# Selective scan and LUT feed-forward on eight cores: weight planes built for pairs of tiles

## The chip, the cores and the metric

The kernel runs on the 8 cores of one Trainium2 chip. Each core computes 256 of the 2048 tokens (batch `core // 2`, half `core % 2`) and shares nothing with the others. The metric is the device time of the slowest core, in microseconds.

## The reference, cut to what matters

```
# x (4,512,512), ctx (4,512,256); z = layernorm(x), used as (b, channel 512, token 512)
xin = in_proj_w @ ctx^T                         # 512 channels x 512 tokens
u   = silu(causal_conv4(xin) + conv_b)          # 4 taps per channel
dt_lo, B, C = split(x_proj_w @ u, 16, 16, 16)
delta = softplus(dt_proj_w @ dt_lo + dt_b)
for n in range(16):                             # "states"
    h_n[t] = exp(delta*A_n)[t] * h_n[t-1] + (delta*u)[t] * B_n[t]
y = sum_n h_n * C_n + D*u
x = x + (y * silu(z))^T
# feed-forward; every weight is a 16-entry table looked up by a 4-bit index
gate, up, down = lut[gate_idx], lut[up_idx], lut[down_idx]   # 1376x512, 1376x512, 512x1376
x = x + (silu(n @ gate^T) * (n @ up^T)) @ down^T             # n = layernorm(x)
```

## The kernel before, in words

A core scans all 512 tokens of its window (the second core of a batch needs the first half for the state; the first core has zeros there, masked by `keep`) and keeps 256. The 512 channels are ET = 4 tiles `et` of 128 partitions. The engines' programs are written out by hand, each in order, with semaphores between them.

**Setup.** TensorE projects, ScalarE copies to `xpad`. The convolution of channel tiles 0 and 1 is four matmuls each by diagonal matrices (`conv_diag`), that of tiles 2 and 3 four instructions each on VectorE. ScalarE makes tanh, VectorE `u` (`take`). TensorE makes `xdbl`, ScalarE copies it, TensorE multiplies by `dt`, ScalarE makes `delta` (Softplus) and, with another table, the decays. VectorE makes `du` = delta x u and the first state's `h` from `du` and the first row of B, which came back from DRAM, repeated over the partitions (`b_rows`). GpSimd normalises the gate (`norm_gate`).

**Scan.** For state n, ScalarE writes exp(delta A_n) of each channel tile into one of three banks (`decay`), GpSimd writes du x B_n into one of four `h` buffers (`state(n)`, L321), VectorE runs four scans (L704), TensorE transposes the last 256 tokens (`turn`, L935), ScalarE multiplies them by C_n (`weigh`, L441), and a DMA of GpSimd's queue that adds on the way adds them to `acc_d` or `z_t` (`add`, L332, L336).

**Decoding beside it.** The weights of the feed-forward come as int32 indices in NS = 28 tiles of 1024 (two of 768) columns. For a tile s, SyncE loads the indices into both halves of the partitions (`load_idx`), ScalarE turns each into a code 2^index of 16 bits (`cast`, L415), VectorE makes four planes by shift and mask (`planes`, L639), and TensorE multiplies pieces of each plane, read as fp8, by `table`: 2 parts of 16 matmuls (L860). Each part is a unit in one of three banks; ScalarE copies it to `w_gu` or `wd` (`copy_units`, L408). `SCAN_STEPS` says how many tiles are decoded after each state, one or two, each in one go. `state(n)` waits until the planes made after the scans of n-2 are there, so that GpSimd works beside the scans. The last five tiles of `down` are decoded in the feed-forward part by selections on VectorE (`select`, L751) from lines of ScalarE (`line`, L528).

**End of the scan.** GpSimd merges the sums (`merge`), VectorE adds the last state, gates, adds x, takes the statistics (L797, L799) and normalises to `xn`. TensorE transposes, ScalarE and VectorE split into `xt_hi` and `xt_lo` (L820), then 11 steps of gate and up (L980) run, with the down products (L989) four steps behind. Each step's activations are split on VectorE (`gate`, `low_h`).

Of the kernel before, what the change touches and what calls it, by code (L numbers as in the profile page):

```python
# [30 lines left out]
P = 128  # L31
# [5 lines left out]
def mamba_ffn(nc, ctx_t, x_gate, x_own, win_t, conv_w, conv_b, xproj_t, dt_t, dt_b, a_log, d_skip, lut_rep, shape_c,  # L37
# [28 lines left out]
    PLANES = 4  # L66
    PASSES = 2 * PLANES
# [15 lines left out]
    def unit_no(s):  # L83
        return 2 * s
# [4 lines left out]
    with ctx:  # L89
# [21 lines left out]
        halves = sb("halves", [P, 2 * ET + 1])  # L111
        cb_half, d_half, keep_half = halves[:, 0:ET], halves[:, ET:2 * ET], halves[:, 2 * ET:2 * ET + 1]
# [22 lines left out]
        nsc = sb("nsc", [P, 3, TT])  # L135

# [34 lines left out]

        with ExitStack() as decoding:
            plane = sb("plane", [P, 2, PLANES, KG * P], U16, stack=decoding)
            xg_sb = sb("xg_sb", [P, ST, HID], stack=decoding)
            sb("beside_planes", [P, PLANES * KG * P - ST * HID], stack=decoding)
            idx_in = sb("idx_in", [P, 2, KG * P], I32, stack=decoding)
            idx_s = sb("idx_s", [P, 2, KG * P], U16, stack=decoding)
# [11 lines left out]
        names = """warm_ready cw_loaded cb_loaded vec_loaded consts_loaded lut_loaded xg_loaded proj_loaded  # L189
            x_loaded  # L190
            idxd_loaded half_ready halves_ready proj_half pad_zero setup_act diag_ready skip_diag nega_ready b_first lut_step table_ready xp_ready xpad_ready v_ready
            vh_ready u_ready xdbl_ready xdbl_copied dt_ready delta_ready du_ready db_block ctt_ready ct_ready ud_ready ud_copied zstat zpow zn_ready ztanh_ready
            gz_ready gzt_ready gz_copied b_stored idx_cast planes_ready unit_ready unit_copied db_done dec_done scan_done
            ht_ready yp_ready y_even y_odd merged accd_done x1_ready fin_stat npow xn_ready xnt_ready xhi_ready
# [4 lines left out]
        idx_loaded = [sem(f"idx_loaded{i}") for i in range(2)]  # L199
        in_loaded = [sem(f"in_loaded{k}") for k in range(KM)]  # L200
        conv_step = [sem(f"conv_step{i}") for i in range(2)]
        b_loaded = [sem(f"b_loaded{i}") for i in range(2)]
# [7 lines left out]
        U_ORDER = (2, 3, 0, 1)  # L210
        V_COUNT = {2: 1, 3: 2, 0: 4, 1: 6}
# [3 lines left out]
        GATING = 2  # L215
# [6 lines left out]
        IN_SCAN = 2  # L222
# [5 lines left out]
        def early(n):  # L228
            return max(0, SCAN_STEPS[n + 1] - SCAN_STEPS[n] - 1)

# [863 lines left out]
```

## Time and profile before

| | us |
|---|---|
| runs | 223.07, 224.66, 249.65 (median 224.66) |
| profiled execution, whole | 223.03 |
| its span on the slowest core (core 4) | 221.2 |
| spans of all cores | 215.9 to 221.2 |
| busy: TensorE, VectorE, ScalarE, GpSimd | 202.2, 194.6, 166.7, 102.1 |
| setup: last take of `u` ends; copy of `xdbl` starts; last delta ends | 22.3; 23.79; 29.4 |
| landing of 512 KB of indices; of a 512 KB load of B | 5.3; 7.7 |

The span runs from the first to the last instruction of the core. A group's row gives line, engine, operation, output <- input, shapes, count, then busy time, the mean of one in ns, and the idle time before it with what ended it. A row of the timeline gives start, length, and what ran; rows of one kind in a run are merged.

### The profile page before, as it was taken

The page shows a single profiled execution, that of the slowest core. Times are in us where ns is not written, and L with a number is a line of the kernel's source. Part 1 is how long each engine was busy: PE and PEld are TensorE (multiplying, and loading weights), DVE is VectorE, ACT ScalarE, POOL GpSimd, SP SyncE. Part 2 cuts the span into 40 slices and gives each one's busy share as a digit, 9 for nine tenths or more (in the row PEclk, how much of TensorE's full clock was granted, in tenths as well). Part 3 has the DMA queues.
Part 4 walks back from the last instruction along what each step waited for, and adds up shares of the span by engine and source line. Part 5 has one row for each costly group of instructions (what it writes and reads, how often), then busy time and mean ns, then how long its engine had stood idle before and what let it go on. Part 6 is the DMA issues. An engine that isn't in the chain of part 4 may idle for free. (4 is left out here: it accounts for less than half of the span.)

```text
span 221.2 us, 3880 instructions; the slowest of 8 cores (215.9 to 221.2 us)
## 1 busy us (share of the span) xinstructions
PE 202.2 (91%) x1456; PEld 113.8 (51%) x1456; DVE 194.6 (88%) x325; ACT 166.7 (75%) x272; POOL 102.1 (46%) x57
## 2 busy tenths in 40 slices
PE   7999999999996999997999968998856699999994
PEld 2443336555553455553555534454532488777851
DVE  0688999999979979989999979499999999999952
ACT  2068787989989589989799897589768778987220
POOL 0300099767586629477756983709442021022200
PEclk9999958999999699999999995899996999999999
DMA  6795140369999768969798999697200000000002
GB/s 155 159 296 161 71 173 9 124 144 201 217 247 238 179 156 273 229 173 241 198 214 180 230 186 227 151 202 156 98 0 0 1 0 3 1 0 3 0 0 95
DMA packets 13554, 29.83 MB, mean 135 GB/s; under 512 B 4416, under 2 KB 4800, under 8 KB 13536
## 3 DMA queue, kind: packets, MB, share of 16 engines
q1 hardware_dynamic: 8592, 21.93, 35.8%
q0 software_dynamic: 2016, 7.47, 18.8%
q10 hardware_dynamic: 2928, 0.19, 0.9%
q8 instruction: 11, 0.18, 0.3%
q14 instruction: 7, 0.06, 0.1%
HBM read 22.87 MB, written 0.56 MB: 106 GB/s over the span
## 5 line engine op out<-in xcount | busy, mean ns | idle before, releaser
L860 PE MATMUL bank<-plane,table 128*64 128x512 fp8e4 (+1 forms) x896 | 104.9, 394 | 1.6 <-DVE plane L639 1.6
L321 POOL TENSOR_TENSOR h<-du,b_rows 128x2048 f32<-128x2048 f32 x15 | 69.2, 4614 | 32.2 <-DVE plane L639 32.2
L704 DVE TENSOR_TENSOR_SCAN h<-bank,h 128x512 f32<-128x512 f32 x64 | 74.0, 1205 | 10.2 <-ACT bank L424 10.0
L860 PEld LDWEIGHTS bank<-plane,table 128*64 128x64 f16 x896 | 52.2, 115 | 49.2 <-issue 10.8
L639 DVE TENSOR_SCALAR plane<-idx_s,side_mask 128x1024 uint16<-128x1024 uint16 (+1 forms) x112 | 49.1, 505 | 0.8 <-ACT idx_s L415 0.5
L424 ACT ACTIVATE bank<-delta,neg_a 128x512 f32<-128x512 f32 x64 | 41.8, 692 | 0.0
L408 ACT CAST w_gu<-bank 128x512 f16<-128x512 f32 (+1 forms) x44 | 24.4, 586 | 8.9 <-PE bank L860 8.8
L415 ACT ACTIVATE idx_s<-idx_in 128x1024 uint16<-128x1024 int32 (+1 forms) x28 | 29.5, 1054 | 1.4 <-DVE plane L639 1.1
L980 PE MATMUL bank<-xt_hi,w_gu 128*128 128x256 f16 (+1 forms) x176 | 29.9, 273 | 0.6 <-ACT xt_hi L561 0.5
L935 PE MATMUL bank<-consts,h 128*128 128x128 f32 x128 | 20.4, 292 | 6.8 <-DVE h L704 5.5
L528 ACT ACTIVATE pair<-bit,lut_s,lut_d 128x512 f32<-128x512 int16 x35 | 25.5, 803 | 0.0
L980 PE MATMUL bank<-xt_lo,w_gu 128*128 128x256 f16 (+1 forms) x88 | 23.6, 273 | 0.7 <-DVE xt_lo L820 0.7
L751 DVE COPY_PREDICATED pair<-bits,pair 128x2048 f32<-128x2048 int16 (+2 forms) x15 | 23.2, 1547 | 0.0
L935 PEld LDWEIGHTS bank<-consts,h 128*128 128x128 f32 x128 | 14.3, 144 | 15.3 <-DVE h L704 7.3
L378 POOL TENSOR_TENSOR wd<-pair,wd 128x512 f16<-128x512 f32 x5 | 5.8, 1160 | 33.1 <-ACT wd L536 33.1
L980 PEld LDWEIGHTS bank<-xt_hi,w_gu 128*128 128x128 f16 (+1 forms) x176 | 17.4, 100 | 3.5 <-issue 0.8
L441 ACT ACTIVATE y_part<-bank,ct 128x512 f32<-128x512 f32 x28 | 17.6, 683 | 0.0
L989 PE MATMUL bank<-wd,h_hi 128*128 128x512 f16 (+1 forms) x44 | 14.2, 379 | 0.0
L408 ACT CAST wd<-bank 128x512 f16<-128x512 f32 x12 | 6.9, 589 | 7.9 <-PE bank L860 7.9
L980 PEld LDWEIGHTS bank<-xt_lo,w_gu 128*128 128x128 f16 (+1 forms) x88 | 8.6, 100 | 2.8 <-DVE xt_lo L820 1.3
L336 POOL DMA_DIRECT2D z_t<-y_part x6 | 5.3, 892 | 7.0 <-ACT y_part L441 7.0
L445 ACT COPY xpad<-bank 128x512 f32<-128x512 f32 x4 | 2.3, 586 | 8.0 <-PE bank L873 8.0
(108 smaller groups left out, 176.6 us busy)
## 6 DMA issues: line engine op xcount, KB each, us to landing
idx_in<-in_idx_gu SPq DMA_DIRECT2D x20, 512.0 KB, 5.3
b_rows<-b_scratch SPq DMA_DIRECT2D x7, 512.0 KB, 7.7
acc_d<-y_part POOLq DMA_DIRECT2D x7, 512.0 KB, 6.8
z_t<-y_part POOLq DMA_DIRECT2D x6, 512.0 KB, 7.2
idx_in<-in_idx_dn SPq DMA_DIRECT2D x12, 256.0 KB, 6.3
xg_sb<-in_x_gate SPq DMA_DIRECT2D x1, 1024.0 KB, 9.8
idx_in<-in_idx_gu SPq DMA_DIRECT2D x2, 384.0 KB, 5.3
idx_d<-in_idx_dn POOLq DMA_DIRECT2D x1, 640.0 KB, 10.0
```

Source lines behind the costliest of these rows:

```text
L321: pool.tensor_tensor(h[:, n % HSLOTS], du[:], b_rows[:, g % 2, n % GRP:n % GRP + 1, :].to_broadcast([P, ET, L]), ALU.mult).then_inc(S["db_ ...
L408: act.copy(dst, bank[DEC_BANK[k % 3]][:, 0:w]).then_inc(S["unit_copied"], 1)
L415: act.activation(idx_s[:, s % 2, 0:w], idx_in[:, s % 2, 0:w], ACT.Exp, scale=LN2)\
L424: act.activation(decay_bank(n, et)[:], delta[:, et, :], ACT.Exp, scale=neg_a[:, et, n:n + 1]).then_inc(S["dec_done"], 1)
L441: act.mul(part[:, tt, :], bank[TURN_BANK[tt]][:], ct[:, tt, n:n + 1]).then_inc(S["yp_ready"], 1)
L528: act.activation(pair[:, j % 2, k, :], bit0[:, j % 2, :], ACT.Identity, scale=lut_d[:, k:k + 1], bias=lut_all[:, 2 * k:2 * k + 1]).then_in ...
L639: dve.tensor_scalar(plane[:, s % 2, q, 0:w], idx_s[:, s % 2, 0:w], abs(by), side_mask[:, 0:1], ALU.logical_shift_left if by > 0 else ALU.l ...
L704: dve.tensor_tensor_scan(h[:, n % HSLOTS, et, :], decay_bank(n, et)[:], h[:, n % HSLOTS, et, :], 0.0, ALU.mult, ALU.add).then_inc(S["scan_ ...
L751: dve.copy_predicated(dst[:, :, 0, 0, :], bits[:, i:i + 1, :].to_broadcast([P, k, HID]), dst[:, :, 1, 0, :]).then_inc(S["level"] if i == 2 ...
L860: m = pe.matmul(bank[DEC_BANK[k % 3]][side * HALF:(side + 1) * HALF, 0:w] .rearrange("p (c n) -> p c n", c=cuts), table[:, b * PLANES + q, ...
L935: m = pe.transpose(bank[TURN_BANK[tt]][:, et * P:(et + 1) * P], h[:, n % HSLOTS, et, OWN + tt * P:OWN + (tt + 1) * P], ident)
L980: m = pe.matmul(bank[GU_BANK[j % 4]][0:r, part * TO:(part + 1) * TO], w_gu[:, c0 + c * r:c0 + (c + 1) * r], v[:, c, :], start=(k == 0), st ...
```

## The change

Tiles are handled in 14 pairs p. SyncE loads the indices of both tiles of a pair, each once, into one half of the partitions; one cast makes both tiles' codes; four DMAs from SBUF to SBUF spread these into both halves (`spread`); one instruction makes one plane of both tiles (`group`). TensorE's decoding is cut into steps of four matmuls, 13 or 14 between two turns, and the last tile follows the last turn. The gate is turned in decoding banks. Also:

- the first tap of convolution tiles 0 and 1 is ScalarE's, and VectorE adds the bank to it; the order of `u` is 2, 0, 3, 1, ahead of all planes and the table; GpSimd makes `table`, `d_diag` and `du` of three channel tiles; the mask `keep` is applied in the copy of `xdbl`
- the first row of B comes from a matmul into a bank; from the third pair of rows on B is loaded by GpSimd's queue instead of SyncE's
- the tanh of the gate waits for the normalisation before the first scan's queue goes on, and the second pair's planes wait for it too, as they overwrite `xg_sb`
- at the end the merge is by halves, the first half's statistics are two sums (one by ScalarE), `xt_lo` comes before `select(0, 0)`

```diff
+        GROUPS_MADE = (4, 8, 12, 16, 20, 23, 26, 29, 32, 36, 40, 43, 46, 49, 52, 56)
+        STEPS = 2 * PLANES
+        def turn_at(n):
+            return 2 * STEPS + n * (NS - 3) * STEPS // (DS - 1)
...
+            def load_pair(p):
+                if p >= 2:
+                    sp.wait_ge(S["idx_cast"], p - 1)
+                for t in range(2):
...
+                    sp.dma_start(dst, src).then_inc(idx_loaded[p % 2], 16)
+            def spread(p):
+                w = width(2 * p)
+                sp.wait_ge(S["idx_cast"], p + 1)
+                if p >= SPREADS:
+                    sp.wait_ge(S["planes_ready"], PLANES * (p - SPREADS + 1))
+                for t in range(2):
                     for side in range(2):
+                        sp.dma_start(idx_s[side * HALF:(side + 1) * HALF, p % SPREADS, t, 0:w],
+                                     code[t * HALF:(t + 1) * HALF, p % 2, 0:w]).then_inc(code_spread[p % SPREADS], 16)
...
+            for p in range(2, NS // 2):
+                spread(p)
+                if p + 2 < NS // 2:
+                    load_pair(p + 2)
...
             norm_gate()
             for n in range(1, DS):
+                state(n)
+                if n % GRP == 1 and (n + 3) // GRP < NGRP:
+                    load_b((n + 3) // GRP)
+                if n >= 2 and n != 3:
                     add(n - 2)
...
+            for n in range(DS - 1):
+                if n == 0:
+                    decay(ET + DEC_RING)
+                weigh(n)
+                u = units_at(n)
+                copy_unit(u // 2, u % 2)
                 if n:
+                    decay((n + 1) * ET + DEC_RING)
+                behind_unit(u)
+                for u in range(units_at(n) + 1, units_at(n + 1)):
+                    copy_next(u)
+                if n + 2 < DS:
+                    for r in range((n + 2) * ET, (n + 2) * ET + DEC_RING):
                         decay(r)
...
+            def group(g):
+                p, q = g // PLANES, g % PLANES
+                w, by = width(2 * p), SHIFTS[q]
+                dve.wait_ge(code_spread[p % SPREADS], spread_count(p))
+                if p == 1:
+                    dve.wait_ge(S["zn_ready"], ST)
+                if p >= 2 and q < PLANES - 1:
+                    dve.wait_ge(S["plane_free"], (p - 2) * (PLANES - 1) + q + 1)
+                if p >= 2 and q == PLANES - 1:
+                    dve.wait_ge(S["unit_ready"], unit_no(2 * p - 3) + 2)
+                dve.tensor_scalar(plane[:, p % 2, q, :, 0:w], idx_s[:, p % SPREADS, :, 0:w], abs(by), side_mask[:, 0:1],
...
+            def first(et):
...
+                dve.tensor_tensor(h[:, 0, et, :], du[:, et, :], bank[2][:], ALU.mult).then_inc(S["db_block"], 1)
...
             for n in range(DS):
                 turn(n)
-                for s in range(SCAN_STEPS[n], SCAN_STEPS[n + 1]):
-                    decode(s)
+                decode_steps(turn_at(n), turn_at(n + 1) if n + 1 < DS else NS * STEPS)
```

## Rows read from the trace of the kernel before

**Rows 1.** Two stretches: length; PE, PEld, DVE, ACT, POOL busy (instructions); clock, DMA share, GB/s.
```profile
33.00:162.60 129.60, 121.23 (x1025) 66.59 (x1020) 118.67 (x171) 110.50 (x178) 87.07 (x35) 0.96 0.79 182
162.60:221.20 58.60, 49.33 (x355) 35.01 (x354) 51.31 (x96) 37.65 (x65) 7.64 (x8) 0.97 0.03 10
```
**Rows 2.** The chain that ended last: start, length, what.
```profile
175.83 12.18 PE bank L980 x110
...
191.93 1.29 PE bank L989 x6
...
211.50 6.49 PE bank L989 x30
```
**Rows 3.** Groups of instructions by line, shapes apart.
```profile
L704 DVE TENSOR_TENSOR_SCAN h<-bank,h 128x512 f32<-128x512 f32 x64 | 74.0, 1205 | 10.2 <-ACT bank L424 10.0
...
L424 ACT ACTIVATE bank<-delta,neg_a 128x512 f32<-128x512 f32 x64 | 41.8, 692 | 0.0
L415 ACT ACTIVATE idx_s<-idx_in 128x1024 uint16<-128x1024 int32 x26 | 27.8, 1070 | 1.4 <-DVE plane L639 1.1 <-DMA idx_in<-in_idx_gu 0.3
```
**Rows 4.** Timeline of one state, and the planes of a narrow tile.
```profile
80.91 7.10 PE L860 MATMUL bank<-plane,table 128*64 128x512 fp8e4 x64
...
87.94 1.17 PE L935 MATMUL bank<-consts,h 128*128 128x128 f32 x8
89.04 7.10 PE L860 MATMUL bank<-plane,table 128*64 128x512 fp8e4 x64
...
88.21 3.23 DVE L639 TENSOR_SCALAR plane<-idx_s,side_mask 128x1024 uint16<-128x1024 uint16 x8
91.36 3.44 DVE L704 TENSOR_TENSOR_SCAN h<-bank,h 128x512 f32<-128x512 f32 x3
...
126.69 1.38 DVE L639 TENSOR_SCALAR plane<-idx_s,side_mask 128x768 uint16<-128x768 uint16 x4
```
**Rows 5.** Timeline of VectorE: the scans of the first and the second state.
```profile
32.98 4.79 DVE L704 TENSOR_TENSOR_SCAN h<-bank,h 128x512 f32<-128x512 f32 x4
...
40.91 2.33 DVE L704 TENSOR_TENSOR_SCAN h<-bank,h 128x512 f32<-128x512 f32 x2
```
**Rows 6.** The waits.
```profile
DVE h L704 <- ACT bank L424: 10.0, 11, 3.0
```
**Rows 7.** Planes at 36 to 42 us; GpSimd's state and normalisation; planes at 153 us.
```profile
L639 DVE TENSOR_SCALAR plane<-idx_s,side_mask x4: 474/474/2122, 37.7 to 40.5; 128x1024 uint16<-128x1024 uint16 x4
...
34.99 4.53 POOL L321 TENSOR_TENSOR h<-du,b_rows 128x2048 f32<-128x2048 f32 x1
...
L346 POOL TENSOR_SCALAR x<-xg_sb,zsc x4: 550/551/3725, 29.7 to 34.5; 128x256 f32<-128x256 f32 x4
...
153.04 5.10 DVE L639 TENSOR_SCALAR plane<-idx_s,side_mask 128x1024 uint16<-128x1024 uint16 x8
```
**Rows 8.** Granted clock of TensorE in 40 slices of 5.53 us, in tenths.
```profile
PEclk9999958999999699999999995899996999999999
```
**Rows 9.** GpSimd's issues of additions.
```profile
L332 POOL DMA_DIRECT2D acc_d<-y_part x7 | 6.6, 943 | 0.0
```
**Rows 10.** Timeline of VectorE behind the last scan and in the feed-forward part.
```profile
163.35 0.75 DVE L790 SCALAR_TENSOR_TENSOR acc_d<-bank,ct,acc_d 128x512 f32<-128x512 f32 x1
...
171.68 0.54 DVE L811 TENSOR_SCALAR xn<-x,nsc 128x512 f32<-128x512 f32 x1
...
174.48 1.29 DVE L820 TENSOR_TENSOR xt_lo<-bank,xt_hi 128x512 f16<-128x512 f32 x2
...
190.64 0.76 DVE L778 TENSOR_TENSOR h_lo<-q_gate,h_hi 128x256 f16<-128x256 f32 x2
```
**Rows 11.** DMA queues (share of 16 engines) and issues (count, KB, us to landing).
```profile
q0 software_dynamic: 2016, 7.47, 18.8%
...
b_rows<-b_scratch SPq DMA_DIRECT2D x7, 512.0 KB, 7.7
acc_d<-y_part POOLq DMA_DIRECT2D x7, 512.0 KB, 6.8
```

More of the change, by code:

```diff
@@ L461, in _ @@
                 if i == 2:
-                    cast(1)
-            act.wait_ge(S["vec_loaded"], 48)
+                    act.wait_ge(S["setup_act"], 1)
+                    act.mul(neg_a[:], neg_a[:], -1.0).then_inc(S["nega_ready"], 1)
+            cast(1)
             act.preload_act_table_set("softplus")
             act.wait_ge(S["xdbl_ready"], 1)
-            act.copy(xdbl[:], bank[6][0:NX, :]).then_inc(S["xdbl_copied"], 1)
-            act.wait_ge(S["halves_ready"], 3)
-            for et in range(ET):
-                act.mul(d_diag[:, et, :], ident, d_half[:, et:et + 1]).then_inc(S["skip_diag"], 1)
+            act.mul(xdbl[:, 0:OWN], bank[6][0:NX, 0:OWN], keep[0:NX, :]).then_inc(S["xdbl_copied"], 1)
@@ L471, in _ @@
+            act.copy(xdbl[:, OWN:], bank[6][0:NX, OWN:]).then_inc(S["xdbl_copied"], 1)
             for et in range(ET):
@@ L713, in _ @@
                     dve.scalar_tensor_tensor(zn, z_tanh, 1.0, zn, ALU.add, ALU.mult).then_inc(S["gz_ready"], 1)
+                if n + 1 < DS:
+                    for g in range(GROUPS_MADE[n], GROUPS_MADE[n + 1]):
+                        group(g)
             def lowest_bit(j):
@@ L800, in _ @@
[L800 to L808 removed]
+            last_sum(0)
@@ L844, in _, with decode @@
         def _(pe):
[L845 removed]
+            def decode(s, part, q):
                 w, cuts = unit_cols(s), ST if s < NH else 1
[L847 to L865 removed]
@@ new lines, in decode @@
+                k = unit_no(s) + part
+                if k >= 3 and q == 0:
+                    pe.wait_ge(S["unit_copied"], k - 2)
+                if part == 0:
+                    pe.wait_ge(S["planes_ready"], s // 2 * PLANES + q + 1)
+                if s == 0 and part == 0:
+                    pe.wait_ge(S["table_ready"], 1)
+                both = plane[:, s // 2 % 2, q, s % 2, 0:2 * w].bitcast(F8)\
+                    .rearrange("p (c side n two) -> p side c n two", c=cuts, side=2, two=2)
@@ new lines, in decode @@
+                for b in range(2):
+                    for side in range(2):
+                        m = pe.matmul(bank[DEC_BANK[k % 3]][side * HALF:(side + 1) * HALF, 0:w]
+                                      .rearrange("p (c n) -> p c n", c=cuts),
+                                      table[:, b * PLANES + q, part * HALF:(part + 1) * HALF],
+                                      both[:, side, :, :, b],
+                                      start=(q == 0 and b == 0), stop=(q == PLANES - 1 and b == 1))
@@ L867, in _, with decode_steps @@
+                if q == PLANES - 1:
+                    m.then_inc(S["unit_ready"], 1)
+                elif part == 1 and s % 2 == 1:
+                    m.then_inc(S["plane_free"], 1)
+            def decode_steps(first, end):
+                for x in range(first, end):
+                    decode(x // STEPS, x // PLANES % 2, x % PLANES)
+                    if x == GATE_TILE * STEPS - 1:
+                        for tt in range(TT):
+                            turn_gate(tt)
             pe.wait_ge(S["warm_ready"], 1)
```

470 lines of the change are left out of this document (247 added, 223 removed).

## The prediction

> **What bounds the kernel now.** I read the busy time by stretches first. To 33 us runs the setup, to 162.6 us the scan with the decoding of the weights, then the feed-forward part [rows 1]. In the scan VectorE is busy 118.7 of 129.6 us, TensorE 121.2, ScalarE 110.5: three engines within a tenth of one another, so one alone explains little and the order of the queues counts. The chain that ended last says what the end hangs on: from 175.83 us TensorE runs without a gap to 218.0 [rows 2]. So there are three sums: when the second state's scans start, how long a state lasts until the last turn, and how long it is from there to that gapless stretch and through it.
>
> Next, what one state costs each engine [rows 3]. **VectorE**: four scans take 4.57 us, 4.49 to the next instruction. Planes: eight of 1024 codes start at 88.21 and the next scan at 91.36, 0.40 each once the first has started; four of 768 take 1.38 with the tail of about 0.35 of the last, some 0.33 each [rows 4]. There are 1.73 tiles (26 over 15 states), so 6.9 planes, 2.8 us: 7.3 in all. **TensorE**: 64 decoding matmuls from 80.91 to 87.94, 7.03 us or 0.44 per four, and 1.10 for the turn of a state, to 89.04 [rows 4]: 6.1 + 1.1 = 7.2. **ScalarE**: its 110.5 us over 15 states are 7.4, of which four decays 2.8 and 1.73 casts of 1.07 us 1.9 [rows 1, 3]. Real states take (162.6 - 40.91)/15 = 8.1 us, from the second state's first scan [rows 5] to the end of the last (162.6, where I cut the stretches). In it VectorE has 15 x 4.49 = 67.4 of scans, 23 x 1.60 + 2 x 1.33 = 39.5 of planes and about 1.2 for one gating instruction, 108.1 of 121.7 us. Of the 13.6 lost, 10.0 are waits for a decay of ScalarE [rows 6], whose queue holds both copies of a tile and a cast ahead of the fourth decay, and copies wait for TensorE. Another 1.8 is a port: at 153.04 eight planes took 5.10 us instead of 3.3 [rows 7].
>
> **That port.** Of four planes at 37.68 three take 0.474 us or less and one 2.12, ending when GpSimd's `state(1)`, of 4.53 us from 34.99, ends. The other way round, GpSimd's first normalising instruction takes 3.73 us against 0.55 of the others, until VectorE's run of multiplications with two operands in SBUF is over [rows 7]. Scans and a state's multiplication of 4.54 run side by side without harm. So a plane and a GpSimd operation add up, whoever comes first.
>
> **The change, part by part.**
>
> *Planes for pairs*: 56 groups, of which four come before the first scans, four between the first and the second state's, 48 later. The slope between 768 and 1024 codes is (0.40 - 0.33)/256 = 0.27 ns a code, so 2048 codes cost 0.40 + 0.28 = 0.68 us, where two separate ones cost 0.80. Bounds: 0.60 (the slope could be smaller, as 0.33 is read through one tail) and 0.80 (no saving). I take 0.68, as both forms run here. *Casts once per pair*: 14 instead of 28 of 1.07 us, 15 us less on ScalarE, 0.9 per state. *Spreading*: four copies of 128 KB per pair through SyncE's queue, which also loads half as many indices. SyncE issues six instead of two to four per pair at about 0.43, 2.6 of some 12 us. Queued behind a spread, which waits for the planes of three pairs before, is the load for two pairs on; both run over a pair's length ahead. Cast p+3 is made when pair p is first copied and used over two pairs later, some 20 us, against landings of 5.3 to 7.7 us of 512 KB today (table of the profile). I cost it at nothing; with that cover gone, a landing once per pair. *First row of B by a matmul*: it lies on TensorE before the third `dt` product, 0.86 us (the fp32 pair of 512 columns), with three warm matmuls, some 0.6.
>
> *Start.* On TensorE six of eight convolution taps stay, and VectorE instead adds a bank twice. VectorE does its taps to 18.2, takes and sums to about 21.9, where today's last take ends at 22.3. But the second cast now stands ahead of ScalarE's table load, so the copy of `xdbl`, now two instructions, ends at the same 24.3. The four deltas end near 30.2 instead of 29.4, because of the matmuls between. `du` for three tiles is now GpSimd's, 1.1 us each (a quarter of 4.54); VectorE's first four groups, at 24.9 to 27.6, hold the port against it, so these end at 28.8, 29.9, 31.0, VectorE's own `du` at 31.7, and the scans start near 33.0: as today, 32.98 [rows 5]. Behind GpSimd's three products wait the normalisation, 1.7 for two small instructions and 4 x 0.55 [rows 7], until 35.0, then `state(1)` to 39.6, and the second pair's planes, which overwrite `xg_sb` and wait for it. By the port, they wait for that state, today at 39.5 as well. Four groups of 0.68 behind 39.6 let the second scans start at **42.3**, against 40.91: 1.4 later, with 4 tiles of planes made instead of 3. ScalarE's tanh of the gate now waits for the normalisation until 35.0, and behind it stand a copy, a cast, both copies of the skip term and decays 5 to 7: 1.1 + 0.6 + 1.0 + 1.1 + 1.9, done at 40.7, in time. Bounds: 40.2 (deltas as early as today and planes ahead of the state) and 45 (all in series).
>
> *A state.* Behind 42.3 VectorE has 67.4 + 48 x 0.68 = 32.6 + 1.2 = 101.2: the scans could end at 143.5. TensorE has from the end of turn 0 (41 to 44, by whether the first tile again runs at the half clock, 1.2 GHz, as today in the sixth slice [rows 8]) to turn 15 200 steps of 0.44, 14 turns of 1.10, one turned gate 1.1, less 1.3 for narrow tiles: 103.2, so 144 to 147. ScalarE has 6.5 per state. The last tile is decoded after turn 15, while VectorE sums: off the path. The fourth decay now stands right behind `weigh` and one copy. After the end of scans n it can be done at 1.0 + 1.3 + 0.6 + 0.6 = 3.5 (or one scan later, 4.2) and is needed at 2.4 + 3.4 = 5.8. A late TensorE eats this, though: the three decays of the state after next stand behind a copy that ends about with turn n+1, leaving about 1 us. With two engines within 2% I keep **5 us** of the 13.6 lost; bounds 1 (both 1.8 of port and 10.0 of waits gone) and 12 (nothing gained by order). End of the scans: 144 + 5 = **149**, against 162.6, 13.6 less.
>
> *B's rows on GpSimd's queue.* Each second state adds an issue of about 0.9 (an addition's row [rows 9]) to the addition's 0.9: 1.8 within the 2.0 of three groups, so `state` isn't late, costing nothing, and up to 0.9 each if late. Transfers: two additions and one load per two states on that queue.
>
> *End.* VectorE's chain from 163.35 to the second `xn` at 171.68 loses a statistics and an aggregate, 0.72 + 0.22, and gains 0.1: 0.8 less. `xt_lo` goes ahead of `select(0, 0)` of 2.47, which pushed it to 174.48 [rows 10]: the gapless stretch starts 1.0 earlier. But VectorE has no idle time from there to 211 either, and now stands idle 0.9 before `xt_lo`; its `h_lo` for tiles 1 and 2 starts at 190.64, tile 1 done at 191.0, where TensorE wants it at 191.93 [rows 2, 10]. With TensorE 1.0 earlier and VectorE 0.9 later, the stretch waits 1.0 there. So this part returns nothing, and with 0.1 for the last `h_lo`, which has least slack, 0.7 is left of the 0.8; bounds 0 and 1.8.
>
> The sum: 221.2 - 13.6 - 0.7 = 206.9 us of span. The profiled execution took 223.03, 1.8 more than its span; its companions 223.07 and 224.66 (the third, 249.65, I set aside as disturbed). So 208.7 against 223.0, and about 209.5 for a median.
>
> **A rule that speaks against it.** The issue of an addition by GpSimd, which mostly lies beside planes, took 0.94 us in the mean of seven [rows 9]. The Trainium skill ("SBUF — State Buffer", Two separate sides) says that while VectorE holds the shared port pair, GpSimd can't write the descriptors of its own DMAs. By that rule the loads of B, moved from SyncE to GpSimd, would stall beside planes. The trace does not bear it out for additions, whose rows are as short as that; their landings don't tell.
>
> **Rivals.** *Plane pairs save nothing*: 0.80 each, 52 x 0.12 = 6.2 more, 215.5. For it: only two widths were seen. Against: the slope. *TensorE becomes the bound and drops its clock*: a slice of 5.5 us at a granted 0.6 loses 2.2 us, the pair 5 and 8 3.9 [rows 8]. One of each, and the start at 44 with TensorE's 147, make 6 to 9 more: 216 to 218. For: TensorE's 103.2 is above VectorE's 101.2. *Port*: a GpSimd issue is held up by planes as the normalisation was by multiplications [rows 7]. The six loads of B wait out the planes, 1.8 us each, and push `state` into the next planes, where it blocks one for as long: 6 x 1.8 = 10.8 for the issues and the blocked planes, and up to 2 for the additions: 222, within 2% of before. Against: the additions' short rows. The rule of the page above names this mechanism. *The queue falls behind*, slower than before: landings take 6.8 for an addition and 7.7 us for B [rows 11]. If GpSimd's queue served one transfer after another, two additions and one load took 21.3 us per two states, against 14.2 that two states last; from there on it decides. Price 7.1 x 6 = 43, some 252. Against: its packets took 18.8% of 221.2 us, 41.6 for 14 transfers, 3.0 each, so about 9 of 14.2.
>
> **How the numbers follow.** Forecast 0.60 (204 to 213), pairs save nothing 0.12, TensorE and clock 0.15, port 0.08, queue 0.05. The range from 204 (waits of 1, the end's 1.8) to 218 (the first two rivals) leaves out 0.13 and some of the forecast's edge. Within 2% of the time before is about what a measurement of this kernel can't tell from no change. Faster by more: 0.60 + 0.12 + 0.15 = 0.87; within: 0.08; slower: 0.05.
>
> **What the profile would show.** `plane` rows x56 with a pitch of 0.68 between scans (0.80: the second case). The second state's first scan at 42.3. `turn` 15 near 149. Waits of VectorE for ScalarE's decays at 2 to 4 us instead of 10.0. No plane over 1 us but near 38. B's issue at 0.9, followed by a state that starts with its scans. TensorE's wait for `h_lo` or `q_gate` near the second down product of 1 us. I am wrong if the spread codes come late (planes waiting for DMA), if the states' length is over 7.8 us, or if ScalarE's copies turn up as what planes or decays wait for.

## The result and the profile after

The changed kernel took 211.12 us in the median of four runs (210.18 to 218.09) against 224.72 us of the kernel before in four runs on the same chip (223.07 to 249.65). The ratio is **0.941 (95% interval 0.935 to 0.948)**: 13.2 us less. Forecast were 209.5 us, in a range of 204 to 218. The profiled execution took 210.18 us, its slowest core, number 6, 208.3 of them; the sum of the prediction had said 208.7 and 206.9. Runs in which the cores of a die ran at a lower clock and took longer are left out of all ratios and means; the profiled runs of `base_after` (mildly) and `b_on_sp` were of this kind, and of the second the end part isn't used.

The three stretches of the changed kernel on core 6, cut at the start of the first scans and near the end of the last (149.86); columns as in [rows 1]:

```profile
0.00:37.30 37.30, 34.19 (x77) 11.73 (x79) 25.43 (x51) 16.84 (x26) 14.48 (x27) 0.86 0.67 164
37.30:149.70 112.40, 110.71 (x994) 62.06 (x992) 107.91 (x117) 97.07 (x163) 94.58 (x40) 1.00 0.87 203
149.70:208.30 58.60, 53.22 (x392) 37.30 (x388) 51.27 (x95) 39.32 (x69) 8.73 (x8) 0.97 0.03 10
```

The middle stretch fell from 129.6 to 112.4 us, the last stayed at 58.6 and the first grew from 33.0 to 37.3. In the middle one VectorE is busy 107.9 us, 4.5 less than there are, and ScalarE 97.1 instead of 110.5. TensorE is busy 110.7, so it stands idle for 1.7 us only, where it had 8.4. All of the gain was made between the first and the last scan, and a part of it was given back ahead of the first.

The groups that answer to [rows 3, 6, 9], and the granted clock by slices of 5.2 us, which answers to [rows 8]:

```profile
L802 DVE TENSOR_TENSOR_SCAN h<-bank,h 128x512 f32<-128x512 f32 x64 | 73.2, 1201 | 5.0 <-ACT bank L499 5.0
L724 DVE TENSOR_SCALAR plane<-idx_s,side_mask 128x2048 uint16<-128x2048 uint16 (+1 forms) x56 | 40.3, 777 | 0.1
L490 ACT ACTIVATE code<-idx_in 128x1024 uint16<-128x1024 int32 (+1 forms) x14 | 14.6, 1043 | 3.7 <-DMA idx_in<-in_idx_gu 3.7
L382 POOL DMA_DIRECT2D acc_d<-y_part x7 | 9.1, 1299 | 0.0
PEclk9999965999999999999999999999998799999999
```

VectorE waits 5.0 us for decays instead of 10.0. An addition's issue by GpSimd takes 1.30 us in the mean instead of 0.94. VectorE's row of planes is misleading: 777 ns is a duration with the tail in which the next instruction already runs. The pitch stands in the timeline, here of one stretch of VectorE in the steady part, start and length in us, which answers to [rows 4]:

```profile
81.92 2.06 DVE L724 TENSOR_SCALAR plane<-idx_s,side_mask 128x2048 uint16<-128x2048 uint16 x3
83.89 4.56 DVE L802 TENSOR_TENSOR_SCAN h<-bank,h 128x512 f32<-128x512 f32 x4
88.36 2.11 DVE L724 TENSOR_SCALAR plane<-idx_s,side_mask 128x2048 uint16<-128x2048 uint16 x3
90.81 4.63 DVE L802 TENSOR_TENSOR_SCAN h<-bank,h 128x512 f32<-128x512 f32 x4 [0.33 <-ACT bank L499]
```

Three groups take 1.97 us to the next scan, 0.66 each, and four of them at 41.80 (below) 2.74, 0.685 each. The state from 83.89 to 90.81 lasts 6.92 us, with a wait of 0.33.

TensorE's side of the steady part: first its waits for scans at the turns in the kernel before, then a piece of the chain that ended last in the changed kernel (start, length):

```profile
PE bank L935 <- DVE h L704: 5.5, 9, 0.8
```
```profile
62.62 6.16 PE bank L965 x56
68.78 1.02 PE bank L1055 x8
69.80 5.73 PE bank L965 x52
75.54 1.03 PE bank L1055 x8
```

In the changed kernel core 6 has no such wait of TensorE, and from 60.5 to 117 us the chain runs through its decoding and turns, with hardly anything else. Two states take TensorE 13.95 us there (62.62 to 76.57), 6.97 each.

The start, on VectorE and then on TensorE. It answers to [rows 5], and it is where the forecast missed most:

```profile
25.30 4.75 DVE L724 TENSOR_SCALAR plane<-idx_s,side_mask 128x2048 uint16<-128x2048 uint16 x4
29.96 1.27 DVE L784 TENSOR_TENSOR h<-du,bank 128x512 f32<-128x512 f32 x2
34.84 0.69 DVE L791 TENSOR_TENSOR du<-delta,u_sb 128x512 f32<-128x512 f32 x1 [3.61 <-ACT delta L556]
...
37.32 4.57 DVE L802 TENSOR_TENSOR_SCAN h<-bank,h 128x512 f32<-128x512 f32 x4 [0.59 <-ACT bank L499]
41.80 2.81 DVE L724 TENSOR_SCALAR plane<-idx_s,side_mask 128x2048 uint16<-128x2048 uint16 x4
44.54 2.32 DVE L802 TENSOR_TENSOR_SCAN h<-bank,h 128x512 f32<-128x512 f32 x2
```
```profile
26.00 1.12 PE L1019 MATMUL bank<-xdbl,dt_sb 16*128 16x512 f32 x2
27.05 0.49 PE L1013 MATMUL bank<-warm 128*128 128x512 f16 x1
27.47 2.07 PE L1015 MATMUL bank<-xdbl,consts 48*128 48x512 f32 x2
29.47 2.07 PE L1019 MATMUL bank<-xdbl,dt_sb 16*128 16x512 f32 x2
31.48 0.61 PE L1013 MATMUL bank<-warm 128*128 128x512 f16 x1
32.01 2.07 PE L1019 MATMUL bank<-xdbl,dt_sb 16*128 16x512 f32 x2
```

The second `dt` product takes 1.12 us, the row of B and the two products behind it 2.07: the granted clock fell to 0.50, the level of 1.2 GHz, between them. VectorE waits 3.61 us for the last delta.

### The profile page after: what moved, and what is told of

It reads as the page before. It is cut to its first block, busy times and chain, and to the rows that moved or that the text cites. A ratio compares the mean times of both kernels' runs of the same rounds, so it can differ in the third digit from the quotient of the medians.

```text
span 208.3 us, 3894 instructions; the slowest of 8 cores (205.7 to 208.3 us)
## 1 busy us (share of the span) xinstructions
PE 198.1 (95%) x1457; PEld 111.1 (53%) x1457; DVE 184.6 (89%) x262; ACT 153.2 (74%) x257; POOL 117.8 (57%) x73
## 3 DMA queue, kind: packets, MB, share of 16 engines
q0 software_dynamic: 3024, 10.62, 24.7%
## 4 chain that ended last, share of the span: by engine, by line
PE 69%; DVE 12%; ACT 9%; DMA 4%; issue 3%; SPq 1%; DVEq 0%; ACTq 0%
PE bank L965 33%; PE bank L1096 15%; PE bank L1105 7%; PE bank L1055 6%; DMA idx_in<-in_idx_gu 4%; PE bank L1019 3%; ACT bank L499 3%; PE bank L988 3%; DVE h L802 2%; PE bank L984 2%; ACT code L490 2%; ACT w_gu L468 2%; DVE delta L744 1%; DVE delta L740 1%; SPq L277 1%
## 5 line engine op out<-in xcount | busy, mean ns | idle before, releaser
L965 PE MATMUL bank<-plane,table 128*64 128x512 fp8e4 (+1 forms) x896 | 100.1, 380 | 0.7 <-ACT w_gu L468 0.7
L802 DVE TENSOR_TENSOR_SCAN h<-bank,h 128x512 f32<-128x512 f32 x64 | 73.2, 1201 | 5.0 <-ACT bank L499 5.0
L965 PEld LDWEIGHTS bank<-plane,table 128*64 128x64 f16 x896 | 49.6, 111 | 45.4 <-issue 4.2
L724 DVE TENSOR_SCALAR plane<-idx_s,side_mask 128x2048 uint16<-128x2048 uint16 (+1 forms) x56 | 40.3, 777 | 0.1
L1096 PE MATMUL bank<-xt_hi,w_gu 128*128 128x256 f16 (+1 forms) x176 | 31.0, 281 | 0.5 <-ACT xt_hi L642 0.5
L468 ACT CAST w_gu<-bank 128x512 f16<-128x512 f32 (+1 forms) x44 | 25.3, 580 | 7.3 <-PE bank L965 7.2
L1055 PE MATMUL bank<-consts,h 128*128 128x128 f32 x128 | 17.7, 280 | 0.1
L490 ACT ACTIVATE code<-idx_in 128x1024 uint16<-128x1024 int32 (+1 forms) x14 | 14.6, 1043 | 3.7 <-DMA idx_in<-in_idx_gu 3.7
L418 POOL TENSOR_TENSOR du<-delta,u_sb 128x512 f32<-128x512 f32 x3 | 4.1, 1365 | 8.9 <-ACT delta L556 8.8
L382 POOL DMA_DIRECT2D acc_d<-y_part x7 | 9.1, 1299 | 0.0
```

The lines of the kernel that those rows point to most:

```text
L468: act.copy(dst, bank[DEC_BANK[k % 3]][:, 0:w]).then_inc(S["unit_copied"], 1)
L490: act.activation(code[:, p % 2, 0:w], idx_in[:, p % 2, 0:w], ACT.Exp, scale=LN2)\
L724: dve.tensor_scalar(plane[:, p % 2, q, :, 0:w], idx_s[:, p % SPREADS, :, 0:w], abs(by), side_mask[:, 0:1], ALU.logical_shift_left if by > ...
L802: dve.tensor_tensor_scan(h[:, n % HSLOTS, et, :], decay_bank(n, et)[:], h[:, n % HSLOTS, et, :], 0.0, ALU.mult, ALU.add).then_inc(S["scan_ ...
L965: m = pe.matmul(bank[DEC_BANK[k % 3]][side * HALF:(side + 1) * HALF, 0:w] .rearrange("p (c n) -> p c n", c=cuts), table[:, b * PLANES + q, ...
L1055: m = pe.transpose(bank[TURN_BANK[tt]][:, et * P:(et + 1) * P], h[:, n % HSLOTS, et, OWN + tt * P:OWN + (tt + 1) * P], ident)
```

## The experiments

Twelve kernels ran in three sets, each set on one chip. The changed kernel itself was one of them and came out at 0.949 (0.944 to 0.955) there: the same kernel lay 0.8% apart on two chips, with intervals that overlap, and a ratio, which goes by the slowest core, tells less here than the stages of all eight cores. The table has medians over the cores of one profiled execution each: start of the first scans, from there to the end of the last scan, from there to the end of the span, the span, VectorE's waits for decays. Behind them stands the median span of the cores again, as the mean over all executions kept (`all`: two to five of a kernel, more of the one before), and then the ratio to the kernel before. Where the two spans differ, the profiled execution was not a typical one.

```
                first  scans   tail   span  waits    all  ratio
before            33.1  126.9   58.5  219.8    7.9  219.3
changed           36.2  112.5   58.3  206.7    4.9  207.0  0.941 (0.935-0.948)
base_after        36.3  112.4   58.3  207.4    4.8  207.2  0.949 (0.944-0.955)
single_planes     35.5  116.9   58.0  210.3    1.2  210.1  0.966 (0.954-0.977)
cast_twice        36.0  118.1   58.3  212.6   10.1  212.5  0.971 (0.964-0.978)
late_decay        36.3  115.1   58.2  209.5    7.1  208.6  0.958 (0.952-0.964)
whole_tiles       35.8  113.7   60.2  209.8    5.7  210.1  0.960 (0.952-0.967)
dt_first          34.6  112.0   58.3  205.1    3.5  205.3  0.943 (0.937-0.949)
start_order       34.0  114.4   58.0  207.2    4.7  206.2  0.940 (0.936-0.945)
fill_u            36.7  112.5   58.4  207.9    4.8  207.3  0.945 (0.940-0.949)
load_first        36.2  112.1   58.3  207.2    2.9  207.3  0.946 (0.942-0.950)
b_on_sp           36.0  111.2      -      -    3.5  206.7  0.949 (0.940-0.958)
select_first      35.9  112.5   57.9  206.8    4.9  206.6  0.947 (0.940-0.953)
warm_turn         36.0  112.6   58.3  206.7    4.9  206.9  0.944 (0.940-0.948)
```

The first set and `cast_twice` undo one part each; the others look for what the start, the loads and the end cost. `base_after` is the measure for its set:

> The changed kernel itself, unchanged, on the chip of the three others: every theory expects what was measured of it, a ratio of 0.941 to the kernel before (0.935 to 0.948), about 210 to 211 us.

### Which part made the scans shorter

**Planes in two instructions.**

```
-   dve.tensor_scalar(plane[:, p % 2, q, :, 0:w], idx_s[:, p % SPREADS, :, 0:w], ...)
+   for t in range(2):
+       m = dve.tensor_scalar(plane[:, p % 2, q, t, 0:w], idx_s[:, p % SPREADS, t, 0:w], ...)
```

> The changed kernel with each group of planes made as two instructions of 1024 codes instead of one of 2048. The prediction's theory: VectorE's own work sets the length of a state, and a pair of separate instructions costs 0.80 us where one costs 0.68, so some 52 groups cost 0.12 more each: +6 us, about 216 to 218, with the state at 7.4 to 7.5 us. Rival: TensorE sets it (7.38 us per state of work), VectorE has slack of that size, and the time grows by under 2 us while VectorE's waits for ScalarE shrink.

The scans' stretch grew by 4.4 us, the span by 3.6. Core 6 from its first scan to the end of the last, with the columns of [rows 1], and then one group of planes of it with the scans behind, start and length:

```profile
35.20:151.90 116.70, 113.35 (x1001) 62.72 (x997) 115.70 (x170) 98.56 (x164) 90.53 (x41) 1.00 0.88 201
```
```profile
101.02 3.31 DVE L725 TENSOR_SCALAR plane<-idx_s,side_mask 128x1024 uint16<-128x1024 uint16 x8
104.25 4.55 DVE L805 TENSOR_TENSOR_SCAN h<-bank,h 128x512 f32<-128x512 f32 x4
```

Eight instructions take 3.23 us to the next scan, 0.81 a pair against 0.685. VectorE is busy 115.7 of 116.7 us, 7.8 more than in the changed kernel, and waits for decays only 1.2 us where it waited 4.9. It is now the bound without a gap, so its added work first filled the 3.7 us of waits and then became time. The theory holds in kind, and the rival's slack does exist, but only those 3.7 us of it: neither of the two got the size alone. Over all executions kept the span is 3.1 us longer.

**Casts made twice.** ScalarE gets 12 casts more, each with a wait for the one before:

```
+   if p >= 2:
+       act.activation(code[:, p % 2, 0:w], idx_in[:, p % 2, 0:w], ACT.Exp, scale=LN2).then_inc(cast_once, 1)
+       act.wait_ge(cast_once, p - 1)
```

> Every cast of codes from the third pair on is made twice into the same tile, which gives ScalarE back the 12 casts of 1.04 us and more that the change took away. Theory of the prediction: ScalarE's work between two states is what the fourth decay waits behind, so that waits of VectorE for decays grow; but the cast now stands behind that decay, and 97 of 112 us are busy: +1 to +3 us, waits of 6 to 8 us instead of 5. Rival one: ScalarE has slack everywhere, under 0.7 us. Rival two: ScalarE's copies become what TensorE waits for, +5 us and more.

The stretch grew by 5.7 us against `base_after`, by more than expected. The same stretch on core 3, and VectorE's wait in it:

```profile
35.10:152.90 117.80, 113.58 (x996) 62.75 (x992) 108.53 (x118) 108.72 (x175) 92.96 (x40) 0.98 0.88 198
```
```profile
DVE h L807 <- ACT bank L504: 9.8, 8, 2.2
```

In the changed kernel core 3 has ScalarE busy 97.5 of 112.0 us and 4.2 us of waits. Now 11.2 us more work make 5.8 us more time at unchanged work of VectorE (108.5), and VectorE's waits grow by 5.6. So here an engine with 13% of idle time passed half of an addition on: its queue is in order, and what is behind the cast is late although it idles elsewhere. The second rival isn't ruled out, though: it asked for over 5 us, and on this core TensorE now waits 2.1 us for ScalarE's copies, where it had no such wait. Late decays and late copies come from the same queue, and this run doesn't separate them. Of the four parts the halved casts cost the most when undone.

**Fourth decay behind both copies; whole tiles.**

```
+   behind_unit(u)
+   copy_next(u + 1)
    if n:
        decay((n + 1) * ET + DEC_RING)
-   behind_unit(u)
...
```


> The fourth decay of a state behind both copies of a tile again, as before the change. Theory: the waits of VectorE for this decay (10.0 us in the kernel before) come back in the states where two copies lie ahead of it, 0.2 to 0.4 us per state: +3 to +6 us, 214 to 217, with the rows of h waiting for ScalarE at 8 to 10 us. Rival: with even steps and half the casts ScalarE has slack, the decay comes in time from either place: under 1 us.

```
-   return 2 * STEPS + n * (NS - 3) * STEPS // (DS - 1)
+   return 2 * STEPS + n * (NS - 3) // (DS - 1) * STEPS
```


> The decoding steps between two states in whole tiles of eight again (8 or 16 per state) instead of the even 13 or 14. Theory of the prediction: even steps keep TensorE and VectorE in step and are a main reason why only 4 to 5 us of waits are left of 13.6; without them states with two tiles have 10.4 us of copies and decoding against 4.5 us of scans ahead of them, and 4 to 7 us of waits come back: 215 to 218. Rival: the waits went because of the fewer casts and the decay that was moved forward; then the time changes by under 1.5 us.

The late decay cost 2.6 us of the stretch and brought waits from 4.9 to 7.1: in kind as expected, but below the 3 to 6 us and the waits of 8 to 10. Over its four executions the span is only 1.6 us longer. Whole tiles cost 1.2 us there, and the waits rose by 0.8 only, so the even steps are not what took most of them away. Another 1.9 us came behind the scans, where I had not looked for it (TensorE and VectorE of core 4):

```profile
146.24 7.10 PE L965 MATMUL bank<-plane,table 128*64 128x512 fp8e4 x64
153.27 1.09 PE L1055 MATMUL bank<-consts,h 128*128 128x128 f32 x8
...
151.16 0.34 DVE L820 TENSOR_SCALAR bit<-idx_d 128x512 int16<-128x512 int16 x1
154.07 0.75 DVE L888 SCALAR_TENSOR_TENSOR acc_d<-bank,ct,acc_d 128x512 f32<-128x512 f32 x1 [2.57 <-ACT wd L468]
```

VectorE waits 2.57 us at 151.5: TensorE has 64 matmuls, sixteen steps, ahead of the last turn and reaches it at 153.27, 2.1 us behind the last scan. In the changed kernel there are 56, the last scan ends at 149.86, the turn starts at 150.16, and `acc_d` at 150.97 without a wait.

Undone one at a time, the four parts cost 4.4 + 5.7 + 2.6 + 1.2 = 13.9 us of this stretch, against 14.4 by which the whole change shortened it. That the sum comes so near proves little: parts undone alone share waits, the change also has a part that costs here (B's rows, below), and each number is of one execution.

### What the start costs

**No matmuls between the `dt` products.**

```
    for et in range(ET):
-       if et: pe.matmul(... warm ...)
-       if et == 2: pe.matmul(bank[2][:], ... xdbl[:] ...)        # first row of B
        ... dt product
+   pe.matmul(bank[2][:], ... xdbl[:] ...)
```


> No warm matmuls between the four dt products, and the matmul for the first row of B behind the fourth. In the changed kernel the third product starts at 29.47 and the fourth at 32.01 us, behind 3 warm matmuls and one of 2.07 us at half clock, and VectorE waits 3.6 us for the last delta. Theory: this chain (products, exponential, delta, du) sets the first scans at 37.3 us; without the matmuls between they come 2 to 3 us earlier and the whole is 2 to 3 us shorter, about 208.5. Rival: GpSimd's normalisation until 37.6 or its state until 42 sets the second state's scans, so that the first come earlier and the second don't: 0 to -0.8 us.

The first scans came 1.6 us earlier and the span was 1.6 shorter (1.7 over all executions), less than expected, and not nothing as the rival had it. The ratio, 0.943, doesn't show it: the slowest core of the profiled execution, at 208.1 us, gained 0.2. What came late next, on core 4 (waits in 22 to 45 us: total, times, longest):

```profile
DVE stats L768 <- DMA xg_sb<-in_x_gate: 3.0, 2, 2.0
```

**The rows of the gate were what VectorE waited for there**, so the next kernel made the planes in that hole. It keeps the order of `dt_first` as well, and that of `select_first` (below), so three orders differ from the changed kernel:

```
    for st in range(ST):
+       if st == ST // 2:
+           for g in range(GROUPS_MADE[0]): group(g)
        dve.wait_ge(xg_loaded[...], 16); dve.bn_stats(...)
...
```


> Three orders changed in the changed kernel: no matmuls between the dt products; VectorE makes its first four groups of planes between the two halves of the statistics of the gate, not behind them; selection ahead of the low half of x at the end. Where only the first was done, four of eight cores waited or would wait for the gate's rows by DMA (2.0 and 1.0 us on one of them) while codes lay ready, and GpSimd's du ran into the planes. Theory (the start is one chain that shifts all that follows): the first scans come at 33 to 34 instead of 36.2 in the median of the cores, 2.5 to 3 us less in all, 207.5 to 208.5. Rival (the rest of the start, normalisation and first states, fills the same time; only the 1.6 us of the first experiment come out): 209.5.

The first scans moved to 34.0, 2.2 earlier than in the changed kernel, but in the profiled execution the stretch behind them grew by 2.0, and the span was 207.2 against 207.4. That execution is the longest of the five kept: over all of them the span is 206.2 against 207.2 of `base_after`, so about 1 us is gained. The ratio, 0.940 (0.936 to 0.945) against 0.949 (0.944 to 0.955) on the same chip, says a gain of up to 1% as well. The time is nearer to the rival's 209.5 us than to the theory's 207.5 to 208.5. ScalarE shows where the lead went, here on core 1, which lost the most:

```profile
38.29 1.06 ACT L490 ACTIVATE code<-idx_in 128x1024 uint16<-128x1024 int32 x1 [1.71 <-DMA idx_in<-in_idx_gu]
...
48.59 1.06 ACT L490 ACTIVATE code<-idx_in 128x1024 uint16<-128x1024 int32 x1 [2.27 <-DMA idx_in<-in_idx_gu]
...
56.53 1.06 ACT L490 ACTIVATE code<-idx_in 128x1024 uint16<-128x1024 int32 x1 [1.35 <-DMA idx_in<-in_idx_gu]
```

The casts wait 5.3 us for their indices, the decays stand behind them, and VectorE waits 7.8 us for decays on this core. In the median of the cores the casts wait 4.7 us, against 2.9 in `base_after`. In `dt_first` they wait 2.9 too, and there the whole lead came through; so an earlier start is taken back where it meets late transfers, and not always.

**Seven warm matmuls ahead of the products of u.**

```
    pe.wait_ge(S["xpad_ready"], ET)
+   for _ in range(7): pe.matmul(bank[0][:], warm[:, 0:P], warm[:], start=True, stop=True)
```


> Seven more warm matmuls on TensorE ahead of the products of the convolution's result with the projection, where TensorE waits at about 20 us for VectorE's taps. The granted clock falls to 0.50 at 28 and stays there to about 37 us. Theory: it falls because TensorE did little ahead of it; with the gap filled it stays at 1.00 and what TensorE does from 28 on (dt, row of B, first transposes) takes half the time: -2 to -4 us. Rival: the clock falls all the same, in later slices, and the matmuls come in the way of the products: 0 to +1.5 us.

Nothing was gained, first scans at 36.7. TensorE's clock on core 4, the last but two column, with the columns of [rows 1]:

```profile
24.00:28.00 4.00, 3.94 (x9) 1.07 (x8) 3.97 (x8) 1.60 (x3) 1.72 (x2) 0.94 0.20 54
28.00:32.00 4.00, 4.00 (x5) 1.10 (x5) 1.33 (x3) 0.69 (x1) 1.75 (x2) 0.50 0.98 243
32.00:36.00 4.00, 4.00 (x16) 1.39 (x16) 1.89 (x3) 2.78 (x4) 3.80 (x6) 0.50 1.03 240
```

The gap at 20 us was filled and the clock fell all the same. What makes it fall there stays open.

### The loads

**Indices ahead of the spreads; B by SyncE.**

```
    for p in range(2, NS // 2):
-       spread(p)
        if p + 2 < NS // 2: load_pair(p + 2)
+       spread(p)
```


> SyncE issues the load of the indices for two pairs on ahead of the spreading of the codes of the pair, not behind it. In the changed kernel the cast of the fifth pair's codes waits 3.69 us for indices that were issued at 44.26 behind spreads that waited for planes, and VectorE's scans wait 2.02 us behind that. Theory: the load has no reason to be late, the wait goes, and -1 to -2 us come out at the end. Rival: the first states are short of planes and transfers anyway (16 DMA engines at 0.9 busy there), and the load ahead delays the spread: within 0.5 us of the changed kernel.

```
    for p in range(2, NS // 2):
+       if p in B_AHEAD: load_b(B_AHEAD[p])      # {4: 2, 6: 3, 8: 4, 9: 5, 11: 6, 13: 7}
        spread(p)
...
-   if n % GRP == 1 and (n + 3) // GRP < NGRP:
-       load_b((n + 3) // GRP)
```


> The six later loads of B's rows are issued by SyncE ahead of a spread of codes, not by GpSimd behind a state. The prediction's rival of the shared port would have GpSimd's issues stand beside planes, and a gain of over 3 us here. Theory: those issues took 1.02 us each beside planes and held nobody up, so the time stays within 1 us; a loss of 1 to 3 us if SyncE's queue, which also spreads the codes, then brings them late.

With the indices first, waits for decays fell from 4.9 to 2.9 us, but planes waited for the spread codes instead, up to 4.3 us on a core (total, times, longest):

```profile
DVE plane L724 <- DMA idx_s<-code: 4.3, 3, 2.9
```

The span did not change. With B by SyncE the scans' stretch was 1.3 us shorter than in the changed kernel, 111.2, just outside the 1 us expected, though well under what the port rival asked. Whether the kernel is faster for it isn't shown: only two of its four executions count, their span is 206.7 against 207.2 of `base_after`, and the ratio is the same 0.949. GpSimd in the changed kernel (core 6), then SyncE with B in its queue (core 3):

```profile
42.40 1.02 POOL L372 DMA_DIRECT2D b_rows<-b_scratch  x1 [0.32 <-POOL h L366]
44.71 4.53 POOL L366 TENSOR_TENSOR h<-du,b_rows 128x2048 f32<-128x2048 f32 x1 [1.29 <-DVE plane L724]
...
58.05 0.60 POOL L372 DMA_DIRECT2D b_rows<-b_scratch  x1 [0.30 <-POOL h L366]
```
```profile
42.68 1.21 SPq L268 DMA_DIRECT2D idx_in<-in_idx_gu  x2
44.50 2.36 SPq L277 DMA_DIRECT2D idx_s<-code  x4
46.90 1.21 SPq L268 DMA_DIRECT2D idx_in<-in_idx_gu  x2
48.16 0.57 SPq L312 DMA_DIRECT2D b_rows<-b_scratch  x1
```

GpSimd's issue lies from 42.40 to 43.42, wholly beside planes (41.80 to 44.54) with a pitch of 0.685. The next one, at 58.05, lies beside scans (55.15 to 59.69) and takes 0.60; three more beside planes take 1.01 to 1.04, and one beside narrower planes 0.77. So planes cost an issue 0.4 us, but `state` behind it waits for VectorE's planes anyway. What differs as well is when the 512 KB move. From GpSimd they go at 42.4, beside the indices issued at 44.26, and a cast at 52.43 waits 3.69 us for these; the casts of all eight cores wait 1.6 to 3.7 us in the scans. By SyncE the rows go 6 us later, and the casts of the cores wait 1.3 us at most. The Trainium skill ("DMA: Bandwidth & Descriptors", Issuing engines are not separate DMA queues) says that transfers from any issuing engine run on the same 16 DMA engines, interleaved. The trace fits that: with B, indices and codes under way from both queues, the DMA share is 0.97 to 1.04 from 46 to 52 us. No profile here tells how much of the 1.3 us is the place in time, and how much is the issues of six loads.

### The end

```
-   line_seven(1)
+   select(0, 0)
    ... xt_lo
-   select(0, 0)
+   line_seven(1)
```


> In the end part the selection for the down table's half stands ahead of the two products for the low half of the transposed x, as before the change, and the second stretch of its line behind them. The prediction had the new order gain 1.0 us for TensorE's start and lose it again near the second down product. Theory one (eaten later): the time changes by under 0.4 us. Theory two: TensorE runs without a gap from its start at 160.19 to 205.15 us, so whatever delays its start delays the end: +0.8 to +1.3 us, about 212.2.

```
-   WARM_TURN = 8
+   WARM_TURN = 16
```


> Sixteen instead of eight warm matmuls of TensorE before the products of the end part. In the changed kernel these start at half clock for 3.3 us at 160.19, which loses 1.6 us of TensorE's work. Theory one (VectorE has no slack here; where the clock stayed at 1.00, TensorE waited 0.7 to 0.9 us for it near the second down product or at the start): -0.4 us at most. Theory two (TensorE alone sets the end): -1.3 to -1.6 us.

The chain that ended last in the changed kernel (start, length), which answers to [rows 2]:

```profile
160.19 14.98 PE bank L1096 x120
175.17 1.29 PE bank L1105 x6
...
198.66 6.49 PE bank L1105 x30
```

By this chain TensorE alone sets the end. It doesn't. On core 6, shown here, its clock was 0.61 and 0.54 in two stretches of 2 us from 159.9 on, which lost it some 1.6 us; on five of the eight cores of the same execution it stayed at 1.00, and the tail is 58.3 or 58.4 on all eight. With 16 warm matmuls the clock stayed at 1.00 on all eight cores, and the tail stayed at 58.3. On core 2 of that run, waits of TensorE behind 150 us:

```profile
PE bank L1105 <- DVE h_lo L877: 0.7, 1, 0.7
PE bank L1096 <- ACT xt_hi L642: 0.5, 1, 0.5
PE bank L1096 <- DVE q_gate L871: 0.2, 1, 0.2
```

In the changed kernel the five cores whose clock stayed up have the same wait of 0.7 us for `h_lo`, and the three others don't. So where the clock stays up TensorE gives back at least 0.9 of those 1.6 us as waits for VectorE (0.7 and 0.2), and the end doesn't move. With `select(0, 0)` first the products start no later, wait 0.7 us for `xt_lo`, and the tail is 57.9, 0.4 shorter. Both times theory two, by which TensorE alone counts, fails. That VectorE counts instead is what the waits say; no run here changed its work in the end part.

## Why the prediction was right, and where it was not

**A state (the large term): right in kind.** The pitch of a pair was forecast at 0.68 and is 0.66 to 0.685; the rival that pairs save nothing (0.80) fell, and `single_planes` has 0.81 on the same code. The price of that rival was put at 6.2 us: VectorE's work differed by 7.8 and the stretch by 4.4, since waits took up the rest. From the second state's scans to the end of the last the sum had 101.2 of work and 5 of waits, 106.7 with its rounding (42.3 to 149), and core 6 took 105.3 (44.54 to 149.86) with 4.4 us of decay waits. With the first scans' they are 5.0, above the 2 to 4 us that the profile was to show. Of the waits I had named three causes, and undoing them bears out the cast (5.7 us) and the decay's place (2.6, or 1.6 over all executions), and leaves the even steps with 1.2, plus 1.9 behind the scans.

**The start: the step that failed.** "The four deltas end near 30.2" was 34.8, and "the scans start near 33.0" was 37.3 (36.2 in the median of the cores). I priced the matmul for B's row at 0.86 and the warm ones at 0.6 in all, at full clock; the row of B and the two products behind it ran at half of it, 2.07 for each fp32 pair. That the clock can fall there could be seen in the slices of before [rows 8]; I used that row for TensorE's first tile and for a rival, and not for this term. Taking these matmuls from between gives 1.6 us back. The first four groups, forecast at 24.9 to 27.6, took 25.30 to 30.05, since two of them stood beside GpSimd's `du` and took 1.75 us each: the port was right in kind, but counted only against GpSimd. The second state's scans came 2.2 us late at 44.54, not 4.3: the sum had a hole of 2.1 us between the end of the first scans (37.5) and the planes that wait for `state(1)` (39.6), and with the scans ending at 41.80 there was none left.

**Spreading and loading "at nothing": the second failure.** The cover of some 20 us holds for the codes once they are cast, not for the indices ahead of them. The load for the fifth pair and the spread ahead of it both wait for the third cast, and ScalarE makes that one late, behind the tanh of the gate:

```profile
40.71 1.06 ACT L490 ACTIVATE code<-idx_in 128x1024 uint16<-128x1024 int32 x1
```

The planes of three pairs before, which the prediction names as what a spread waits for (and the expectation of `load_first` with it), play no part in this one. So the load is issued at 44.26 for a cast due at 48.7, and shares the engines with B. It cost a wait of 3.69 us of the cast and 2.0 us of VectorE's on core 6. It also is what takes back a part of the earlier start in `start_order`.

**B by GpSimd: the rival fell by its size, the term was too low.** The rival had each issue of B wait 1.8 us for a run of planes; the rows have 1.01 to 1.04 in all beside full planes and 0.60 beside scans, so 0.4 more. Additions too take 1.30 in the mean instead of 0.94, and those wholly beside planes (at 66.97, 109.23 and 136.33) 1.35 to 1.40; beside the shorter planes of before they had 0.88 to 1.22. The Trainium skill's rule ("SBUF — State Buffer", Two separate sides), that GpSimd can't write its descriptors while VectorE holds the shared ports, is borne out in kind by these rows, if the longer row is that wait; I had read the additions' 0.94 as speaking against it. The cost, put at nothing, was up to 1.3 us of the stretch; when the bytes move and the longer issues aren't told apart. The queue didn't fall behind either: q0 took 24.7% of the span, and no state waited for B's rows.

**TensorE and its clock.** In the scans the granted clock stayed at 1.00, and with that the rival of 216 to 218 fell. But its first half came true: from the end of turn 0 (46.04) to turn 15 (150.16) TensorE took 104.1 us, against its 103.2 of work in the sum. It never waited for a scan on core 6, and VectorE, with 101.2 of work, had more idle time than TensorE. So the sum's 5 us of waits were taken from the side that had slack, and that both sides give nearly the same end is luck. What a lighter TensorE would gain is open, as no run took work from it in the scans; `single_planes` shows only that VectorE becomes the bound once it has 7.8 us more to do. In the end part the clock did drop on three cores, on core 6 for 3.3 us, and cost nothing.

**The end: right, by another way.** Forecast was 0.7 us less, with a chain of VectorE that lost 0.8 and a gain of 1.0 that TensorE gives back near the second down product. The chain to the second `xn` took 7.42 instead of 8.33 us, the products start 10.3 instead of 10.9 us behind the last scan, and the tail is 0.2 shorter. The wait of 1.0 that I forecast shows only on cores whose clock was full, at 0.7 to 0.9; on core 6 of the changed kernel the slow clock stood in its place. That the order costs 0.4 (`select_first`) and not nothing I had not seen.

The errors nearly cancel: 2.2 us late at the second state, 1.4 us less from there on, 0.5 more in the tail, 1.4 in all on a span of 206.9. That they do is luck.

## What to carry to other kernels

Where three engines lie within a tenth of each other, price an edit by what stands behind it in its in-order queue, not by the busy share: here ScalarE at 87% passed half of what it was given on to the end. When transfers are halved in number and linked to a buffer that others free, follow the load of the input as well as that of the output; the cover of one isn't that of the other. And a stretch that the chain gives to one engine without a gap is not proof that it is the bound: compare cores on which it ran faster, or speed it up for a few matmuls, and see whether the end moves.

## What the runs showed of the hardware

A VectorE instruction of this kind, with all in SBUF, has a pitch of 0.66 to 0.685 us for 2048 uint16 codes and of 0.40 for 1024: by these numbers, as an estimate, 0.12 to 0.14 us of each is fixed. An issue of B's load by GpSimd took 1.01 to 1.04 us in the midst of such instructions and 0.60 beside scans, and the instructions kept a pitch of 0.685. GpSimd's multiplication and such a plane held each other up: the `du` of two tiles took 2.93 us for 2 x 1.26, and two of four planes 1.75 each. And TensorE's clock, with seven more matmuls in the gap before it, still fell to 0.50 for 8 us (core 4), while with eight more ahead of the end part it was 1.00 on all eight cores, where it had dropped on three.
